# A decoder layer on one core: paired fills in the third layer, and an expert stage that prepares tokens and gates two groups of four tiles ahead

## The chip, the cores and the metric

The kernel runs on one core of a Trainium2 chip, as one program with one launch. The metric is the device time of that core in microseconds (us). The engines are named as the profile names them: PE (matrix products; PEld is its weight load), DVE (vector), ACT (scalar), POOL (GpSimd) and SP, whose queue issues all DMAs here.

## The reference, cut to what matters

Four sequences of 1024 tokens with 256 channels go through three blocks with a layer norm behind each. The first is a causal attention with a batch norm, the second a cross attention of eight heads. The change leaves both alone. The third block is where it works:

```python
q_in = _apply_rope(xh, sin, cos)                       # 16 heads of 16 channels
q, k, v = q_in @ Wq.T + bq, q_in @ Wk.T + bk, x @ Wv.T + bv
attn = softmax(causal(q k^T / 4))                      # 1024 x 1024 per head
x1 = layer_norm(x + (attn v) @ out_proj_w.T + out_proj_b, ln1_w, ln1_b)
gates = softmax(x1 @ gate_w.T + gate_b)                # 8 experts
top_gates, top_idx = the two largest of gates
moe_out = sum over the two chosen e of top_gates[e] * (x1 @ expert_w[e].T + expert_b[e])
y = layer_norm(x1 + moe_out, ln2_w, ln2_b)
x = layer_norm(x + y)
```

## The kernel before, in words

`build` calls four stages one after the other: `layer1`, `layer2`, `layer3_attention` and `experts`. They pass their results through DRAM. A stage consists of blocks; at the end of a block the engines meet.

Products of full fp32 precision are made by `mm3` (lines 77 to 83): each operand is split into a high part (written by ACT as fp32r) and a low part (made by DVE as the difference), and three fp32r products are summed in PSUM. So a "unit" of two 128-row halves of the contraction is six matmuls.

**Layer 3** works in 16 phases G, four for each sequence b (g = G mod 4), of four heads each. In a phase PE computes for its heads: the transposed scores (`scores`, L1544, with causal masks added by bf16 products, L1550), the product of their exponentials with V (`weighted`, L1564), and, one phase ahead, the *fills* (`fill`, L1510, masks L1518): untransposed scores of the next phase, whose row maxima DVE takes (`maxima`, L1763). The maxima are transposed (`transpose_maxima`, L1531), copied by ACT and sent by DMA into a spare row of the queries. A head has 16 channels; the three split products of a head are stacked to 48 rows, and two heads, p = 0 and p = 1, lie in the lower and the upper 64 rows of the array. In `scores` the two heads' matmuls are issued alternately, beginning with the half that the last fill did not use (`half_of_last`); in `fill` each half is an item of its own.

Beside that, a phase carries *extras*: at g = 1 the rotated and plain transposes and values of the next sequence, at g = 2 its first projections q and k (`qk`) and more values, at g = 3 the other projections, at g = 0 the output projection (`y`) and layer norm (`ln`) of the sequence before. All fills and extras go through a ring of three PSUM banks (`take`, L1458). `attention_order3` (L1160) writes one list of items by hand-set costs: fills and extras are spread over a phase, two insertion points for each of the 12 (chunk, key tile) steps. PE, ACT and DVE each walk through that list in order. `v` and `y` are items of one tile of 128 tokens each (`project_v`, `project_out`: six matmuls of 256 columns); `ln` is a DVE operation (`normalise`, L1796) that waits for the inverse root from POOL (L1705).

The queue of SP goes through its own loop (L1439): for each phase G `load_heads(G + 2)` (24 DMAs, which wait for the projections of these heads), `load_maxima(G + 1, 0)` (4 DMAs), stores and loads, `load_maxima(G + 1, 1)`. At the start DVE rotates the first chunk, and rotates the second when it comes to that chunk's transposes in the list (`first_rotation`, called in `rope_low`).

**Experts.** After a block that loads and splits the weights, a block of its own transposes the first 1024 tokens, splits them and makes the logits (`transposes_and_logits`, `high_parts`, `low_parts`, `logits_out`). Then a loop over the four sequences (`Fori`, L1945) holds one block. In it DVE first turns the logits of eight tiles into gates (L2030 to L2052). PE goes through 32 expert units (`expert_pair`: one tile, two experts, six matmuls of 512 columns) in a ring of six PSUM banks, transposes the gates after unit 3 (L1978) and adds the gated expert biases as a plain fp32 product of 8 rows (L1987). DVE scales each unit's result by its gate and adds it up (L2090, `e_done`), adds the bias product (L2099), takes the statistics of two layer norms (L2061 to L2067) and normalises (L2073). POOL makes the inverse roots (L2012) and the affine part and the residual (L2018 to L2024). At the end of the loop's body PE makes the transposes and the logits of the next sequence, in the banks of the last units. In the fourth turn it does so too, with the first sequence again.

Of the kernel before, what the change touches and what calls it, by code (L numbers as in the profile page):

```python
# [5 lines left out]
F32 = mybir.dt.float32  # L6
# [1153 lines left out]
def attention_order3():  # L1160

    def fills(G):
        side = []
        for n, (t, c, w, zs) in enumerate(FILLS):
            side += [(("fill", G, n, p), len(zs) * w / 0.96 + 110) for p in range(2)]
            if n == EARLY + 2:
                side.append((("mt", G, 0), 100))
        return side + [(("mf", G, 0), 100)]

    def values(b, c):  # L1170
        return [(("x", b, c, k), 700) for k in range(CT)] + [(("v", b, t), 500) for t in range(c * TPC, (c + 1) * TPC)]
# [7 lines left out]
    def output(b, chunks):  # L1179
        side = [(("ct", b, c, k), 700) for c in chunks for k in range(CT)]  # L1180
        tiles = [t for c in chunks for t in range(c * TPC, (c + 1) * TPC)]
        for i, t in enumerate(tiles):
            side.append((("y", b, t), 1500))
            if i >= 2:
                side.append((("ln", b, tiles[i - 2]), 500))
        return side + [(("ln", b, t), 500) for t in tiles[-2:]]
# [17 lines left out]
    for G in range(PHASES):  # L1204
# [15 lines left out]
        weight = [4 * min(CHUNK, (c + 1) * CHUNK - j * P) / 1.2 + 600 for _, c, j in mine]  # L1220
# [93 lines left out]
def layer3_attention(nc, io, x_prev, x_next):  # L1314

    with Scope(nc, "keep3") as keep:
# [5 lines left out]
                 bo=sb("bo", [P, C]), ln1w=sb("ln1w", [P, C]), ln1b=sb("ln1b", [P, C]), nhalf=sb("nhalf", [P, 1]),  # L1322
# [5 lines left out]
        with Scope(nc, "soft3") as s:  # L1328
# [13 lines left out]
            veps, rstd = s.sb("veps", [P, NT]), s.sb("rstd", [P, NT])  # L1342
# [11 lines left out]
            st_done, veps_done, rstd_done, ln_done, aff_w, aff_b, out_st = (  # L1354
                s.sem(n) for n in ("st_done", "veps_done", "rstd_done", "ln_done", "aff_w", "aff_b", "out_st"))
# [5 lines left out]
            for name in order:  # L1361
                if name[0] in ("x", "v", "r", "qk", "mt", "rt", "ct", "y", "fill"):
                    slots.append(name)
            acts = dves = 0
# [16 lines left out]
            def loaded(b):  # L1381

                return 16 * (b // XS_RING3 + (b % XS_RING3 > 0))

# [12 lines left out]
            with nc.Block(no_gpsimd_drain=True) as block:  # L1397
                @block.sync
                def _(sp):
# [57 lines left out]
                def _(pe):  # L1457
# [19 lines left out]
                    def transpose_rope(b, c, k):  # L1477
                        ps = take(("r", b, c, k))
                        pe.wait_ge(rope_done, CHUNKS * b + c + 1)
                        for t in range(TPC):  # L1480
                            last = nc.tensor.transpose(ps[:, t * P:(t + 1) * P], rope[:, t, k * P:(k + 1) * P], ident[:, :])
                        last.then_inc(slot_ps, 1)

                    def project_v(b, t):
                        ps = take(("v", b, t))
                        pe.wait_ge(dve_read, by_dve["x", b, t // TPC, CT - 1])
                        for k in range(CT):
                            last = mm3(nc, ps[:, 0:C], [z[:, k, t % TPC * P:(t % TPC + 1) * P] for z in xT],
                                       [z[:, k, 2 * C:3 * C] for z in W], k == 0, k == CT - 1)
# [10 lines left out]
                    half_of_last = [1]  # L1500

                    def fill(G, n, p):
                        t, c, wd, zs = FILLS[n]
                        ps = take(("fill", G, n, p))
# [3 lines left out]
                        rows = slice(HALF * p, HALF * p + 3 * D3)  # L1508
                        for i, z in enumerate(zs):
                            last = nc.tensor.matmul(ps[:, i * wd:(i + 1) * wd], qs[G % RING3][rows, z, t * P:(t + 1) * P],  # L1510
                                                    ks[G % RING3][rows, z, c * CHUNK:c * CHUNK + wd],
                                                    start=(i == 0), stop=(not diag and i == len(zs) - 1))
                        if diag:
                            part = ps[:, 0:len(zs) * wd].rearrange("p (z w) -> p z w", w=wd)
# [669 lines left out]
```

## Time and profile before

| | us |
|---|---|
| median of 3 runs (lowest, highest) | 2331.3 (2323.08, 2334.91) |
| time of the profiled execution | 2322.79 |
| span of the profiled execution, first to last instruction | 2321.0 |
| PE busy | 2079.0 (90%) |
| DVE busy | 1484.5 (64%) |
| ACT busy | 1128.0 (49%) |
| POOL busy | 346.2 (15%) |
| mean granted clock of PE | 0.924 |

The span is what the trace covers; 1.8 us of the execution's time lie around it. A busy engine is one with an instruction in flight, so a busy PE can still be waiting inside the modelled end of a matmul. The granted clock is 1 at PE's higher level and 0.5 at the lower; a mean between them says which part of a stretch was spent at which level.

### The profile page before, as it was taken

To read this page: it belongs to the slowest core of one execution; us is meant where nothing else is said; L and a number is where in the kernel's file an instruction comes from. 1 tells how busy PE (TensorE), PEld (TensorE's weight loads), DVE (VectorE), ACT (ScalarE), POOL (GpSimd) and SP (SyncE) were. 2 spreads that over 40 slices of the span, in tenths; PEclk is the share of its full clock that TensorE was granted. 3 is DMA by queue.
4 is the path that set the end of the run, shared out by engine and by line. 5 is a ranking of instruction groups with operands and counts; after the bars stand their busy time and mean duration, and the time that the engine had idled before them with its cause. 6 is when DMAs were issued, how large, how long until landed. Compare 5 with 4: busy or idle time off the path is not lost. (4 is left out here: it accounts for less than half of the span.)

```text
span 2321.0 us, 36752 instructions
## 1 busy us (share of the span) xinstructions
PE 2079.0 (90%) x13428; PEld 1581.2 (68%) x13428; DVE 1484.5 (64%) x3256; ACT 1128.0 (49%) x2012; POOL 346.2 (15%) x454
## 2 busy tenths in 40 slices
PE   8899869999999999999728999999999998399888
PEld 6788737888888888888615455555555554277777
DVE  1567646777767677676525665865865774377777
ACT  0344427867768677786412555554554556100000
POOL 0222200000000000000102110302210020233334
PEclk9899978999999999999956999998998999698888
DMA  4111030000000000000031311223122220211110
GB/s 141 55 49 43 28 102 10 10 8 12 19 1 19 1 19 10 1 10 1 32 86 29 73 25 32 43 52 55 29 47 47 37 47 1 97 46 46 54 54 18
DMA packets 71379, 86.54 MB, mean 37 GB/s; under 512 B 15209, under 2 KB 62385, under 8 KB 70961
## 3 DMA queue, kind: packets, MB, share of 16 engines
q1 hardware_dynamic: 70080, 83.64, 14.5%
q8 instruction: 103, 1.69, 0.3%
q10 hardware_dynamic: 1136, 0.73, 0.1%
q14 instruction: 60, 0.48, 0.1%
HBM read 42.12 MB, written 16.78 MB: 25 GB/s over the span
## 5 line engine op out<-in xcount | busy, mean ns | idle before, releaser
L1763 DVE TENSOR_REDUCE soft_mx<-soft_bank 128x1 f32<-128x512 f32 (+3 forms) x640 | 373.4, 629 | 153.9 <-PE soft_bank L1518 114.9
L1660 ACT ACTIVATE soft_pT<-soft_psS 128x1024 f32<-128x1024 f32 (+3 forms) x384 | 303.7, 811 | 182.9 <-PE soft_psS L1550 150.5
L1032 DVE TENSOR_TENSOR attn_pT<-attn_ring,attn_pT 128x512 fp32r<-128x512 f32 (+1 forms) x320 | 218.4, 683 | 134.2 <-ACT attn_pT L962 134.1
L1510 PE MATMUL soft_bank<-keep_ks,soft_qs 48*128 48x512 f32 (+3 forms) x768 | 240.1, 438 | 38.5 <-DMA keep_ks<-soft_qk 18.7
L962 ACT ACTIVATE attn_pT<-attn_ring 128x512 fp32r<-128x512 f32 (+1 forms) x320 | 193.9, 606 | 135.9 <-PE attn_ring L910 68.9
L1010 DVE TENSOR_REDUCE attn_nmax<-attn_psS 128x1 f32<-128x616 f32 x256 | 203.5, 795 | 56.3 <-PE attn_psS L83 54.5
L1544 PE MATMUL soft_psS<-soft_qs,keep_ks 49*128 49x512 f32 (+3 forms) x768 | 212.8, 423 | 22.5 <-DMA soft_qs<-soft_mT 14.5
L1510 PEld LDWEIGHTS soft_bank<-keep_ks,soft_qs 48*128 48x128 f32 x768 | 111.7, 197 | 160.2 <-DVE soft_mx L1763 80.1
L952 ACT ACTIVATE attn_prob<-attn_prob,attn_rinv 128x616 f32<-128x616 f32 x256 | 203.7, 831 | 0.0
L943 ACT ACTIVATE attn_prob<-attn_psS,attn_nmax 128x616 f32<-128x616 f32 x256 | 199.9, 785 | 5.6 <-DVE attn_nmax L1010 5.1
L910 PE MATMUL attn_ring<-keep_ident,attn_prob 128*128 128x128 f32 (+1 forms) x1280 | 191.2, 272 | 1.0 <-DVE attn_pT L1032 0.6
L910 PEld LDWEIGHTS attn_ring<-keep_ident,attn_prob 128*128 128x128 f32 (+1 forms) x1280 | 157.3, 138 | 27.9 <-DVE attn_pT L1032 1.7
L1564 PE MATMUL soft_psO<-soft_pT,keep_V 128*32 128x512 f32 (+3 forms) x1536 | 171.9, 521 | 0.0
L81 PE MATMUL attn_psS<-keep_K,attn_q 128*128 128x308 f32 x512 | 167.1, 326 | 3.0 <-ACT attn_prob L943 1.6
L83 PE MATMUL attn_psS<-keep_K,attn_q 128*128 128x308 f32 x512 | 156.3, 305 | 0.0
L82 PE MATMUL attn_psS<-keep_K,attn_q 128*128 128x308 f32 x512 | 156.2, 305 | 0.0
L81 PE MATMUL attn_psO<-attn_pT,keep_V 128*128 128x512 f32 (+1 forms) x320 | 147.3, 460 | 0.0
L1544 PEld LDWEIGHTS soft_psS<-soft_qs,keep_ks 49*128 49x128 f32 x768 | 103.9, 192 | 48.1 <-ACT soft_pT L1660 16.2
L83 PE MATMUL attn_psO<-attn_pT,keep_V 128*128 128x512 f32 (+1 forms) x320 | 126.3, 395 | 0.0
L82 PE MATMUL attn_psO<-attn_pT,keep_V 128*128 128x512 f32 (+1 forms) x320 | 126.0, 394 | 0.0
L2090 DVE SCALAR_TENSOR_TENSOR moe_acc<-moe_psE,moe_gate,moe_acc 128x256 f32<-128x256 f32 x224 | 95.6, 477 | 41.5 <-PE moe_psE L83 41.4
L851 POOL TENSOR_TENSOR attn_rstd<-attn_veps,keep_nhalf 128x1 f32<-128x1 f32 x32 | 17.7, 552 | 673.3 <-DVE attn_veps L1061 673.3
(286 smaller groups left out, 4563.3 us busy)
## 6 DMA issues: line engine op xcount, KB each, us to landing
soft_qs<-soft_qk SPq DMA_DIRECT2D x192, 64.0 KB, 2.3
keep_ks<-soft_qk SPq DMA_DIRECT2D x192, 64.0 KB, 2.4
x_layer<-attn_xn SPq DMA_DIRECT2D x12, 512.0 KB, 2.9
keep_xs<-x_layer SPq DMA_DIRECT2D x5, 1024.0 KB, 6.2
keep_x1s<-x_attended SPq DMA_DIRECT2D x5, 1024.0 KB, 5.4
keep_xns<-x_layer SPq DMA_DIRECT2D x5, 1024.0 KB, 7.8
fold_x_all<-in_x SPq DMA_DIRECT2D x4, 1024.0 KB, 13.4
keep_xT<-in_xT SPq DMA_DIRECT2D x4, 1024.0 KB, 6.4
```

Of the source, the lines that this page charges most:

```text
L81: nc.tensor.matmul(out, al, bh, start=start, stop=False)
L82: nc.tensor.matmul(out, ah, bl, start=False, stop=False)
L83: return nc.tensor.matmul(out, ah, bh, start=False, stop=stop)
L910: last = nc.tensor.transpose(bank[0:rows, t * P:(t + 1) * P], prob[:, u % 2 * TPC + t, j * P:j * P + rows], ident[:, :])
L943: nc.scalar.activation(prob[:, u % 2 * TPC + t, :].rearrange("p (a w) -> p a w", a=2), psS[n % 2][:, :, 0:JH], ACT.Exp, bias=nmax[:, n % N ...
L952: nc.scalar.activation(prob[:, u % 2 * TPC + t, :], prob[:, u % 2 * TPC + t, :], ACT.Copy, scale=rinv[:, n % NS:n % NS + 1]).then_inc(norm ...
L1010: nc.vector.tensor_reduce(nmax[:, n % NS:n % NS + 1], psS[n % 2][:, :, 0:JH], XY, ALU.max, negate=True).then_inc(max_done, 1)
L1032: nc.vector.tensor_tensor(pT[1][0:rows, g % PT_RING, :], ring[at["p", u, j] % RING][0:rows, :], pT[0][0:rows, g % PT_RING, :].bitcast(F32) ...
L1510: last = nc.tensor.matmul(ps[:, i * wd:(i + 1) * wd], qs[G % RING3][rows, z, t * P:(t + 1) * P], ks[G % RING3][rows, z, c * CHUNK:c * CHUN ...
L1544: last = nc.tensor.matmul(psS[z][:, p, 0:wd], ks[G % RING3][rows, z, j * P:(j + 1) * P], qs[G % RING3][rows, z, lo:lo + wd], start=True, s ...
L1660: nc.scalar.activation(pT[:, (2 * u + z) % 4, :, 0:wd], psS[z][:, :, 0:wd], ACT.Exp, scale=SCALE3).then_inc(exp_done, 1)
L1763: nc.vector.tensor_reduce(heads, bank[at[name] % RING3][:, 0:len(zs) * wd].rearrange("p (z w) -> p z w", w=wd), X, ALU.max).then_inc(dve_r ...
```

## The change: what it does

In layer 3: (1) A fill is one item for both heads. It takes two banks of the ring before its first matmul and issues the matmuls and masks of p = 0 and p = 1 alternately; `half_of_last` is gone. (2) `v` and `y` are items of two tiles, in one bank: twelve matmuls, one copy of 512 columns by ACT for `v`, one addition of 512 columns by DVE for `y`, and one inverse root for both. (3) `ln` is now a small product on DVE (`shifts`) and then two ACT operations (scale and bias), at the same place of the list. (4) At g = 2 SP issues `load_maxima(G + 1, 0)` ahead of `load_heads(G + 2)`. (5) Both first rotations stand at the head of DVE's program, the second in the tile `ctx`. (6) The hand-set costs of the list follow.

In the experts: one block in place of the first block and the loop. A pair of tiles is the step (16 pairs of eight units; `expert_unit` has the same six matmuls). Its ring has five banks, not six. Tokens are transposed by pairs in one bank (`psX`), and by groups of four tiles the logits are made the other way round (8 rows of 512 columns), transposed back, and turned into gates. This is spread among the expert units two groups ahead. The biases are one fp32r product of 24 rows (gates and biases split and stacked), copied by ACT and added to x1 by POOL (`begin`), which gives `acc` its first value. Both normalisations move from DVE to ACT, with `shifts` on DVE. `x1` and `x_prev` are double buffered by sequence. The load block has two small DMAs more and a split of the biases.

```diff
     def fills(G):
...
-            side += [(("fill", G, n, p), len(zs) * w / 0.96 + 110) for p in range(2)]
+            side.append((("fill", G, n), 2 * (len(zs) * w / 0.96 + 110)))
...
     def output(b, chunks):
...
+        for i, tt in enumerate(pairs):
+            side.append((("y", b, tt), 2000))
+            if i > 0:
+                side.append((("ln", b, tt - 1), 600))
+        side.append((("ln", b, pairs[-1]), 1500))
...
-                        if G + 2 < PHASES:
+                        if G + 2 < PHASES and g != 2:
                             load_heads(G + 2)
                         if G + 1 < PHASES:
                             load_maxima(G + 1, 0)
+                        if G + 2 < PHASES and g == 2:
+                            load_heads(G + 2)
...
+                        ps = [take(("fill", G, n, p)) for p in range(2)]
...
                         for i, z in enumerate(zs):
+                            for p in range(2):
+                                rows = slice(HALF * p, HALF * p + 3 * D3)
+                                last = nc.tensor.matmul(ps[p][:, i * wd:(i + 1) * wd], qs[G % RING3][rows, z, t * P:(t + 1) * P],
+                                                        ks[G % RING3][rows, z, c * CHUNK:c * CHUNK + wd],
+                                                        start=(i == 0), stop=(not diag and i == len(zs) - 1))
...
+                    def normalise(b, tt):
+                        act.wait_ge(shift_done, b * NT // 2 + tt + 1)
+                        for t in (2 * tt, 2 * tt + 1):
+                            x = xs[b % XS_RING3][:, t, :]
+                            nc.scalar.activation(x, x, ACT.Identity, bias=shift[:, t:t + 1], scale=rstd[:, t:t + 1]).then_inc(ln_done, 1)
...
+                    def shifts(b, tt):
+                        two = slice(2 * tt, 2 * tt + 2)
+                        dve.wait_ge(rstd_done, b * NT // 2 + tt + 1)
+                        nc.vector.scalar_tensor_tensor(out=shift[:, two], in0=mv[:, two, 0], scalar=-1.0, in1=rstd[:, two],
+                                                       op0=ALU.mult, op1=ALU.mult).then_inc(shift_done, 1)
...
+                    for c in range(CHUNKS):
+                        first_rotation(c)
...
+                    for i in range(PAIRS4):
+                        g, odd = divmod(i, 2)
+                        for u in range(UNITS4):
+                            expert_unit(i, u)
+                            if not odd and u in (0, 2) and g + 2 < QUADS4:
+                                transposes(2 * g + 4 + u // 2)
...
+                            if g + 1 < QUADS4 and (odd if g == 0 else not odd) and u == 1:
+                                gates_across(g + 1)
+                            if not odd and u == 3:
+                                biases(i + 1)
+                            if g + 2 < QUADS4 and (odd if g == 0 else not odd):
+                                if u == (3 if g == 0 else 5):
+                                    logits(g + 2)
+                                if u == (5 if g == 0 else 7):
+                                    logits_back(g + 2)
+                            if odd and u == 6 and g + 1 < QUADS4:
+                                biases(i + 1)
...
+                    for i in range(PAIRS4 + 1):
+                        g, odd = divmod(i, 2)
+                        if i >= 1:
+                            roots("moe", i - 1)
+                            affine(i - 1)
+                        if i + 1 < PAIRS4:
+                            begin(i + 1)
...
+                        if i >= 1:
+                            roots("out", i - 1)
...
+                    for i in range(PAIRS4):
+                        g, odd = divmod(i, 2)
+                        far = g + 2 < QUADS4
+                        for e in range(NE):
+                            expert(i, e)
+                            if not odd and far and e in (0, 2):
+                                low(i + 4 + e // 2)
+                            if i >= 1 and e == 1:
+                                shifts("moe", i - 1)
+                            if i >= 2 and e == 2:
+                                shifts("out", i - 2)
...
+                            if odd and far and e == (5 if g == 0 else 1):
+                                choose(g + 2)
+                            if odd and far and e == (7 if g == 0 else 4):
+                                gates(g + 2)
+                        if i >= 1:
+                            statistics("out", i - 1)
+                        statistics("moe", i)
```

On PE, four pairs are transposed and one group's logits are made ahead of the first unit; the first group's gates and biases follow after its second unit. `choose` is four MAX8, a subtraction and four index searches on DVE; `gates` is seven small DVE operations.

## Rows read from the trace of the kernel before

**Rows 1.** Busy time by stretch: from:to, length, PE, PEld, DVE, ACT, POOL, PE clock, DMA.

```profile
1271.50:1303.80 32.30, 29.82 (x298) 15.13 (x297) 21.85 (x40) 20.49 (x28) 0.00 (x0) 1.00 0.41 83
1347.00:1397.10 50.10, 44.64 (x381) 25.77 (x377) 30.88 (x55) 25.58 (x38) 13.15 (x12) 1.00 0.20 33
1397.10:1441.60 44.50, 42.76 (x343) 23.14 (x343) 25.18 (x47) 23.11 (x32) 0.00 (x0) 0.88 0.22 37
...
2019.00:2035.50 16.50, 12.36 (x64) 12.07 (x64) 2.90 (x5) 2.43 (x5) 0.04 (x1) 0.60 0.01 1
2035.50:2303.00 267.50, 248.50 (x1056) 197.22 (x1056) 204.24 (x680) 20.05 (x28) 97.00 (x134) 0.89 0.14 44
2303.00:2321.00 18.00, 11.51 (x65) 11.04 (x64) 12.33 (x40) 2.39 (x4) 5.40 (x6) 0.66 0.13 43
```

**Rows 2.** The chain that ended last, in time, in the fourth sequence's experts.

```profile
2257.93 0.87 PE moe_psB L1978 x8
...
2261.60 1.05 PE moe_psB L1987 x4
2262.66 0.43 PE moe_psE L81
2263.09 0.24 PE moe_psE L82
...
2274.05 1.06 PE moe_psB L1987 x4
```

**Rows 3.** DVE's groups of instructions, 2035 to 2321: shapes, count, busy, mean ns, idle before.

```profile
L2090 DVE SCALAR_TENSOR_TENSOR moe_acc<-moe_psE,moe_gate,moe_acc 128x256 f32<-128x256 f32 x224 | 95.6, 477 | 41.5 <-PE moe_psE L83 41.4
L2073 DVE TENSOR_SCALAR moe_acc<-moe_acc,moe_mv,moe_rstd 128x256 f32<-128x256 f32 x64 | 31.2, 523 | 0.6
L2061 DVE BATCH_NORM_STATS2 moe_stats<-moe_acc 128x6 f32<-128x256 f32 x64 | 23.8, 413 | 0.1
...
L1922 DVE TENSOR_TENSOR moe_xT<-moe_psE,moe_xT 128x512 fp32r<-128x512 f32 x16 | 11.1, 691 | 4.0 <-ACT moe_xT L1915 3.9
L2064 DVE BATCH_NORM_AGGREGATE moe_mv<-moe_stats 128x2 f32<-128x6 f32 x64 | 9.6, 173 | 0.0
...
L2033 DVE TENSOR_TENSOR moe_ex<-moe_lg,moe_top 128x64 f32<-128x64 f32 x4 | 4.3, 1070 | 0.1
...
L2042 DVE TENSOR_TENSOR moe_is<-keep_number,moe_idxf 128x64 f32<-128x64 f32 x4 | 0.9, 225 | 0.1
```

**Rows 4.** POOL's groups, 2035 to 2321.

```profile
L2012 POOL TENSOR_TENSOR moe_rstd<-moe_veps,keep_nhalf 128x1 f32<-128x1 f32 x64 | 42.9, 710 | 137.0 <-DVE moe_veps L2067 136.9
L2018 POOL TENSOR_TENSOR moe_acc<-moe_acc,keep_ln2w 128x256 f32<-128x256 f32 x24 | 18.5, 788 | 23.6 <-DVE moe_acc L2073 23.6
...
L2005 POOL COPY moe_xn<-keep_xns 128x2048 f32<-128x2048 f32 x4 | 7.6, 1890 | 52.9 <-POOLq L71 52.9
```

**Rows 5.** Waits of PE between 1222 and 1995: engine, line, waited for, total us, times, longest.

```profile
PE soft_psS L1544 <- DMA soft_qs<-soft_mT: 14.5, 4, 3.9
```

**Rows 6.** SP's queue around one of these waits, in time: start us, us, what it issues.

```profile
1377.90 1.80 SPq L1412 DMA_DIRECT2D soft_qs<-soft_qk  x3
...
1393.50 16.99 SPq L1419 DMA_DIRECT2D soft_qs<-soft_mT  x8
```

**Rows 7.** PE in time in layer 3, at the full clock: a fill pair, a fill alone.

```profile
1508.75 0.49 PE L1510 MATMUL soft_bank<-keep_ks,soft_qs 48*128 48x512 f32 x2
1509.09 0.40 PE L1544 MATMUL soft_psS<-soft_qs,keep_ks 49*128 49x512 f32 x2
...
1513.16 0.50 PE L1510 MATMUL soft_bank<-keep_ks,soft_qs 48*128 48x512 f32 x1
1513.59 0.66 PE L1474 MATMUL soft_bank<-keep_ident,keep_xs 128*128 128x128 f32 x4
```

**Rows 8.** Normalising on DVE (L1796, ns min/median/max), and ACT's form in layer 1.

```profile
L1796 DVE TENSOR_SCALAR keep_xs<-keep_xs,soft_mv,soft_rstd x32: 401/804/971, 1473.3 to 1988.7; 128x256 f32<-128x256 f32 x32
...
L529 ACT ACTIVATE keep_xn<-keep_xn,attn_shift,attn_rstd 128x256 f32<-128x256 f32 x16 | 9.5, 593 | 0.0
```

More of the change, by code:

```diff
@@ L1361, in layer3_attention @@
             for name in order:
-                if name[0] in ("x", "v", "r", "qk", "mt", "rt", "ct", "y", "fill"):
+                if name[0] in ("x", "v", "r", "qk", "mt", "rt", "ct", "y"):
                     slots.append(name)
+                elif name[0] == "fill":
+                    slots += [(*name, p) for p in range(2)]
             acts = dves = 0
@@ new lines, in gates_across, with biases @@
+                    def gates_across(g):
+                        pe.wait_ge(g3_lo, g + 1)
+                        for t in range(4):
+                            last = nc.tensor.transpose(psG[0:STACK, t * P:(t + 1) * P],
+                                                       gate3[:, t, :, :].bitcast(F32).rearrange("p s e -> p (s e)"), ident[:, :])
+                        last.then_inc(gT_ps, 1)
+                    def biases(i):
+                        pe.wait_ge(gT_done, i // 2 + 1)
+                        if i >= 1:
+                            pe.wait_ge(b_done, i)
+                        for z in range(2):
+                            last = nc.tensor.matmul(psB[:, z, :], gT[:, i // 2 % 2, columns(i, z)], eb[:, :], start=True, stop=True)
+                        last.then_inc(b_ps, 1)
@@ new lines, in normalise @@
+                    def normalise(kind, i):
+                        act.wait_ge(shift_done[kind], i + 1)
+                        for z in range(2):
+                            x = acc[:, i % (NT // 2), z, :]
+                            nc.scalar.activation(x, x, ACT.Identity, bias=shift[kind][:, i % 2, z:z + 1],
+                                                 scale=rstd[kind][:, i % 2, z:z + 1]).then_inc(ln_done[kind], 1)
+                    high(0)
+                    high(1)
+                    logits_out(0)
@@ L2036, in _ @@
+                        for t in range(4):
                             last = nc.vector.max_index(idx[:, t, :], top[:, t, :], lg[:, t, :])
[L2037 to L2042 removed]
@@ new lines, in statistics @@
+                    def statistics(kind, i):
+                        r, slot = i % 2, i % (NT // 2)
+                        done, each = (e_done, summed(i, NE - 1, 0) - 1) if kind == "moe" else (res_done, 2 * i)
+                        for z in range(2):
+                            dve.wait_ge(done, each + z + 1)
+                            nc.vector.bn_stats(stats[kind][:, r, z, :], acc[:, slot, z, :]).then_inc(st_done[kind], 1)
+                        for z in range(2):
+                            dve.wait_ge(st_done[kind], 2 * i + z + 1)
+                            last = nc.vector.bn_aggr(mv[kind][:, r, z, :], stats[kind][:, r, z, :])
+                        last.then_inc(ag_done[kind], 1)
+                        dve.wait_ge(ag_done[kind], i + 1)
+                        nc.vector.tensor_scalar(veps[kind][:, r, :], mv[kind][:, r, :, 1], EPS, None, ALU.add).then_inc(veps_done[kind], 1)
```

727 lines of the change are left out of this document (391 added, 336 removed).

## The prediction, on record before the result

> **What bounds the kernel now.** I read the busy time by stretch first, for the two stages that change. In layer 3 a phase without extras takes 32.3 us, PE busy for 29.8 of it at the full clock; with the extras of g = 2 it takes 50.1, and the g = 3 phase behind it runs at a mean clock of 0.88 [rows 1]. PE sets the pace, and what it loses are short waits. The expert loop takes 267.5 us, PE busy for 248.5 at a mean clock of 0.89, DVE for 204.2, POOL for 97.0, ACT for 20.1; a prologue of 16.5 stands ahead of it and a tail of 18.0 behind [rows 1]. Then the chain that ended last: it is PE almost throughout. The reader is to see its beat: a bias product (L1987) of 1.05 us, 48 expert matmuls, the next bias product 12.45 us after the first (2261.60 to 2274.05) [rows 2]. That is a pair of tiles. Sixteen of them are 199.2 us; the loop takes 267.5, so 68.3 us lie in what is done once for a sequence: block ends, gates, transposes, splits, logits, and the half clock after them.
>
> **The experts.** Between bias products 48 matmuls take 11.39 us (2262.66 to 2274.05). The first takes 0.43, the next 0.24 [rows 2]: a change of kind costs 0.2, and a matmul of 512 columns 0.234. The new step keeps the 48 matmuls. It loses the old bias product (-1.05) and gains, for each pair:
> - two bias matmuls of 256 columns at half of 0.234, and a change of kind: 0.4;
> - four transposes of 128 columns at 0.87 / 8 = 0.109 [rows 2], and a change: 0.6;
> - half a group's logits (six matmuls of 512 columns, 1.4, and a change: 0.8) and half of its eight small transposes (at 0.109 or less, two changes: 0.65): 1.45.
> So 12.45 - 1.05 + 2.45 = 13.85 us a pair, 221.6 for 16; four transposes and one group's logits (2.4 + 2.3) stand ahead of the first unit: 217. I add 6 us for half clock at the start (a stretch of some 12 us; the prologue has a clock of 0.60 [rows 1]) and 5 for waits on DVE: 228 in place of 267.5, **-39.5 us**.
>
> Is DVE hidden under 13.85? For a pair it has 16 scalings at 95.6 / 224 = 0.43 (6.8), four statistics at 0.37 and four aggregates at 0.15 (2.1), one split at 0.69, four tiny operations and half of 20 for the gates, at most 0.225 each (3.2) [rows 3]: 12.8. It is hidden with 1 us to spare. That is possible because the two normalisations (31.2 us in all) leave it. POOL has six affine operations at 0.77, a start of the sum twice as wide (1.5) and two roots at 0.67 [rows 4]: 7.5. ACT has four normalisations at 0.59 [rows 8] and three copies of like size: 4. Neither bounds. The ring of five banks (not six) holds 5 x 1.4 = 7 us of PE's work, against 2 to 3 us in which DVE does statistics: no cost. Nor do I price the stacked biases or the double buffers otherwise.
>
> The prologue: two small DMAs more at 0.6 each [rows 6], two pairs through transposes (0.9 at half clock), ACT (0.6), DVE (0.69) and their hops, one after the other since they share a bank (4.8), logits at half clock (2.8), copy and back (1.0), choosing (1.9), one more split and transposes (1.6): 13.3 in place of 16.5, **-3**. Tail: after the last unit come four scalings, two statistics sets, a root, a shift, ACT twice 0.6, six affine operations on POOL (4.6; DVE did the last ones before), statistics, root, shift, ACT again, the store: some 19 for 18.0, **+1**. Experts together: **-41**. Bounds: -52 (no waits, no half clock) and -20 (each PE interruption costs 0.6 instead of 0.2: 50 of them).
>
> **The queue of SP at g = 2.** PE waited four times, 14.5 us in all, up to 3.9, for maxima that come by DMA [rows 5]. The queue shows why: 24 head loads run from 1377.90 to 1393.50, and only then go the maxima [rows 6]; the g = 3 phase begins at 1397.1 and stays at 0.88 [rows 1]. The swap sends the maxima as soon as they are copied, ahead of the wait for the projections. It happens for three sequences: 3 x 3.6 (14.5 / 4) = 11. What is late next are the heads themselves: their last load is issued at 1393.5 as before, and the first fill of the next phase wants it at about that time, so 2 of the 3.6 come back: -5. At 0.88 a phase of 44.5 us loses 5.3; I take 2 of it back in each: **-11** together, bounds -27 and 0.
>
> **Fills.** Alone, a fill of 512 columns holds PE for 0.43 us (1513.16 to 1513.59); two of opposite halves hold it for 0.34 before the next scores begin (1508.75 to 1509.09) [rows 7]. So pairing pays, but the rows show pairs already: the two halves stand next to each other in the list and the scores begin with the other half. What is left is mostly the diagonal pieces, whose masks stand between the halves; 12 a phase at some 0.05 (an estimate, half of the 0.09 by which the pair is shorter than the single fill). Against it, an item now needs two of three banks before it starts, so PE waits for DVE where the first half could go alone, and the scores and products queued behind it wait too. I take -8 and +8: **0**, bounds -20 and +20.
>
> **Values, outputs, normalisations.** 16 changes of kind fewer for each of `v` and `y` at 0.2: **-6**. DVE loses 32 normalisations (median 0.804 us, though 0.401 when undisturbed [rows 8]), 24 us in all; on PE's path only what DVE kept waiting in the g = 0 phases: **-5**. ACT gains 32 x 0.59 = 19 us. It is busy for 20.5 of 32.3 in a bare phase [rows 1], so there is room; but it walks the list in order, and exponentials stand behind its wait for the shift: **+6**, bounds 0 and +37 (below). Both rotations up front: the second no longer waits for the first's transposes: **-3**.
>
> Layer 3 together: -11 + 0 - 6 - 5 + 6 - 3 = **-19**. Both stages: -60, from 2322.8 (span 2321.0 and 1.8 around it): 2262.8. The median of the runs is 8.5 above this execution and its lowest run equals it; I go half of that way up: **2267**.
>
> **Rivals.**
> - *POOL and DVE block each other in the experts.* A subtraction of 64 elements took 1.07 us while POOL copied for 1.89; its like took 0.225 [rows 3, 4]. The normalisation of layer 3 takes 0.804 in the median and 0.401 at best [rows 8]. In the new loop POOL is busy for over half of each pair, beside some 7.5 small DVE operations with inputs in SBUF (shifts, two epsilons, half of the gates'). If each waits for a whole POOL operation (0.8), DVE needs 12.8 + 6 = 18.8 us a pair and bounds: 16 x 5 = 80 us, **2345**, slower. It decides from 0.65 us each (17.6 a pair). Against: scalings, most of DVE's work, read PSUM and take 477 ns on the mean while POOL works; the 2 us that I expect (a wait for half an operation, half of the time) cost the 5 above. Chance 0.06. The Trainium skill ("SBUF — State Buffer", Who interferes with whom) has this as a rule: the shared port pair is an exclusive lock, and a DVE instruction with two SBUF inputs waits for a POOL instruction that reads SBUF until it is finished. The subtraction's 1.07 beside the copy agrees with it; the rival's price needs only the rows.
> - *ACT's normalisation holds up the exponentials.* The shift comes after the next pair's addition and statistics (2.1) and a root (0.6), and two ACT operations follow (1.2): 3.5 us at each of 16 places. If half of it reaches PE: +28 in place of +6, and with bank waits of +8: **2297**. For it: ACT's order; against: 12 us of slack in a bare phase. Chance 0.15.
> - *The extras of layer 3 lose their waits.* The g = 2 phase is 17.8 us longer than a bare one; its 24 + 24 matmuls and transposes are worth some 10.5. If fewer slots and a lighter DVE free most of the other 7, in nine phases 25 us more go: **2242**. Chance 0.2.
> - *The preparation isn't ahead.* If each group's chain (split, choose, gates, split gates, across, bias, start: some 7 us) were exposed as at the start, 7 groups give back 49: **2316**. Against: it starts two groups, 55 us, early. Chance 0.06.
>
> **How the numbers follow.** Forecast 2267 with 0.53 (its own range 2250 to 2285). The range 2235 to 2305 takes in the second and third of the rivals. Half a per cent is about what a measurement of this kernel can tell from no change, here 11.7 us: faster is below 2319.6, so the forecast, those two and most of the last are faster, 0.91; 0.04 same; 0.05 slower.
>
> **What would show it.** Experts: 128 units in about 228 us without gaps over 2 us on PE, at full clock after the start; a pair every 13.9 us; DVE 11 to 13.5 busy in each. Layer 3: no wait of L1544's for the maxima at the g = 3 phases, a shorter wait of the first fill for its heads. Wrong if a pair takes over 16 us, if exponentials wait behind `ln`, or if the fills' wait for DVE grows by more than 1 us a phase.

## The result and the profile after

| | before | after |
|---|---|---|
| median (lowest, highest), four runs of each, us | 2329.0 (2323.08, 2334.91) | 2273.0 (2266.94, 2278.61) |
| ratio of the medians, 95% interval | | 0.9759 (0.9721 to 0.9798) |
| time and span of the profiled execution | 2322.79, 2321.0 | 2275.92, 2274.1 |
| layer 3, from its first scores to its last product with V | 701.0 | 708.2 |
| prologue of the experts | 16.5 | 12.4 |
| expert loop | 267.5 | 223.1 |
| tail | 18.0 | 18.1 |

The forecast was 2267, so the total came out within its range. Where it came from did not. Of the 46.9 us between the two spans the experts gave 48.4 (44.4 in the loop, 4.1 in the prologue, -0.1 in the tail), where 41 were forecast. Layer 3 started 6.0 earlier and took 7.2 longer: it gave nothing where 19 were forecast. (The medians lie 56 apart; the profiled execution of the kernel before was its fastest.)

Busy time by stretch of the changed kernel, columns as in [rows 1]: layer 3, a g = 2 and a g = 3 phase, the first steps of the experts, their loop, their tail.

```profile
1265.50:1973.70 708.20, 614.44 (x5620) 321.92 (x5620) 444.58 (x837) 384.57 (x547) 100.03 (x108) 0.92 0.22 40
1343.50:1390.40 46.90, 41.18 (x374) 22.09 (x374) 29.45 (x53) 25.24 (x36) 8.41 (x10) 0.96 0.17 28
1390.40:1431.30 40.90, 36.30 (x358) 19.30 (x356) 28.66 (x49) 22.95 (x32) 4.79 (x3) 1.00 0.29 48
...
2020.50:2032.90 12.40, 7.33 (x27) 4.03 (x27) 3.23 (x16) 2.47 (x4) 0.00 (x0) 0.50 0.51 170
...
2032.90:2256.00 223.10, 216.21 (x952) 161.46 (x950) 166.73 (x587) 59.71 (x118) 105.77 (x143) 0.98 0.11 36
2256.00:2274.10 18.10, 0.07 (x1) 0.00 (x0) 4.99 (x21) 3.17 (x6) 6.23 (x9) 0.57 0.09 29
```

The same view of layer 3 in the kernel before:

```profile
1271.50:1972.50 701.00, 650.25 (x5617) 361.60 (x5620) 456.34 (x874) 374.96 (x533) 104.45 (x119) 0.96 0.22 41
```

Two things are to be seen. In the loop PE is busy for 216 of 223 us at a clock of 0.98 (0.89 before, [rows 1]). In layer 3 PE is busy for 36 us less than before, and the stretch is not shorter: in place of busy time there is waiting and half clock (a mean of 0.92 over 708 us is 113 us at the lower level; 0.96 over 701 was 56).

The beat of the experts, PE in time (start us, us; it answers [rows 2]): the bias matmuls of three pairs, the first and last of which are two pairs apart.

```profile
2124.59 0.50 PE L2005 MATMUL moe_psB<-keep_eb,moe_gT 24*128 24x256 f32 x2
...
2133.70 0.49 PE L2005 MATMUL moe_psB<-keep_eb,moe_gT 24*128 24x256 f32 x2
...
2151.63 0.50 PE L2005 MATMUL moe_psB<-keep_eb,moe_gT 24*128 24x256 f32 x2
```

Two pairs take 27.04 us, 13.5 each; the forecast had 13.85. PE stands idle for 6.9 us in the loop: 4.9 in its first 45 us, for the preparation of tokens and gates, and 2.0 later, in two waits of 0.8 and 1.2 us for tokens that come by DMA. DVE's and POOL's groups (they answer [rows 3, 4]):

```profile
L2262 DVE SCALAR_TENSOR_TENSOR moe_acc<-moe_psE,moe_gate,moe_acc 128x256 f32<-128x256 f32 x256 | 110.8, 477 | 52.7 <-PE moe_psE L83 44.8 <-POOL moe_acc L2175 6.2
...
L2175 POOL TENSOR_TENSOR moe_acc<-moe_bias,keep_x 128x512 f32<-128x512 f32 x16 | 20.7, 1294 | 24.3 <-ACT moe_bias L2083 24.3
```

A scaling takes 477 ns as before. DVE's scalings wait 44.8 us for PE, which they also did before (41.4, [rows 3]); that PE bounds is seen from its own 216 of 223 us. DVE is busy for 166.7 us in the loop, 10.4 a pair, less than the 12.8 of the forecast.

Waits of PE in layer 3 (engine, line, waited for, total us, times, longest; the last line answers [rows 5]):

```profile
PE soft_bank L1520 <- DVE soft_mx L1784: 78.5, 124, 1.8
PE soft_psS L1555 <- ACT soft_pT L1680: 8.4, 19, 1.0
...
PE soft_psS L1555 <- DMA soft_qs<-soft_mT: 2.0, 1, 2.0
```

The waits for maxima by DMA fell from 14.5 us to 2.0. In their place stands the first line: the fills wait 78.5 us for the maxima on DVE, 8.8 before. SP's queue (start us, us, what it issues) shows the swap that [rows 6] lacked:

```profile
1350.01 20.93 SPq L1426 DMA_DIRECT2D soft_qs<-soft_mT  x8
1375.74 1.79 SPq L1419 DMA_DIRECT2D soft_qs<-soft_qk  x3
...
1390.41 1.85 SPq L1419 DMA_DIRECT2D keep_ks<-soft_qk  x3
```

The maxima are out before the first head load, and the last head load is issued at 1392, as late as before. PE waited for heads 1.7 us in all of layer 3, in the three g = 3 phases.

### The profile page after: what moved, and what is told of

Same layout as the page of the kernel before. It is cut to its first block and busy times, and to the rows that moved or that the text cites. A ratio compares the mean times of both kernels' runs of the same rounds, so it can differ in the third digit from the quotient of the medians.

```text
span 2274.1 us, 36337 instructions
## 1 busy us (share of the span) xinstructions
PE 1984.8 (87%) x13220; PEld 1479.6 (65%) x13220; DVE 1424.8 (63%) x3108; ACT 1181.0 (52%) x2121; POOL 349.1 (15%) x450
## 5 line engine op out<-in xcount | busy, mean ns | idle before, releaser
L1520 PE MATMUL soft_bank<-keep_ks,soft_qs 48*128 48x512 f32 (+3 forms) x768 | 162.5, 443 | 101.6 <-DVE soft_mx L1784 79.5
L1520 PEld LDWEIGHTS soft_bank<-keep_ks,soft_qs 48*128 48x128 f32 x768 | 75.8, 198 | 213.7 <-DVE soft_mx L1784 147.2
L1575 PE MATMUL soft_psO<-soft_pT,keep_V 128*32 128x512 f32 (+3 forms) x1536 | 183.6, 553 | 2.3 <-ACT soft_pT L1680 2.3
L1555 PE MATMUL soft_psS<-soft_qs,keep_ks 49*128 49x512 f32 (+3 forms) x768 | 159.9, 424 | 11.1 <-ACT soft_pT L1680 8.4
L2262 DVE SCALAR_TENSOR_TENSOR moe_acc<-moe_psE,moe_gate,moe_acc 128x256 f32<-128x256 f32 x256 | 110.8, 477 | 52.7 <-PE moe_psE L83 44.8
L926 PE MATMUL attn_ring<-keep_Wout,attn_outT 128*128 128x256 f32 x512 | 115.3, 379 | 0.9 <-DVE attn_outT L1048 0.9
```

The lines of the kernel that those rows point to most:

```text
L1520: last = nc.tensor.matmul(ps[p][:, i * wd:(i + 1) * wd], qs[G % RING3][rows, z, t * P:(t + 1) * P], ks[G % RING3][rows, z, c * CHUNK:c * C ...
```

## The experiments

Each kernel was timed in five rounds beside the kernel before. A difference between two kernels is the difference of their ratios times 2330, with both intervals combined. The changed kernel stands in them with the ratio of its second timing, 0.9766. It was timed on another chip than the kernels from the normalisation on, so differences to those hold as far as the kernel before is the same yardstick on both.

**The changed kernel again, and layer 3 of before with the new experts.**

> The changed kernel unchanged, beside the next three on one chip, as their yardstick. Every theory: 2273 us, within the 2267 to 2279 seen so far.

> Layer 3 of the kernel before, experts of the changed one. Theory A (the experts carry the whole gain; in layer 3 the parts that gain and those that lose cancel): 2273 to 2276, since the stretch from the first score of layer 3 to its last product took 701.0 us before and 708.2 after, of which 6 to 7 are an earlier start. Theory B (the forecast's sum: layer 3 gives 19 of the 60): 2329 - 41 = 2288. Experts' loop as in the changed kernel, 223 us.

The first has no edit. The second has attention_order3 and layer3_attention of the kernel before, that is, the whole diff of layer 3 reversed, of which these are the first and the last lines:

```diff
-            side.append((("fill", G, n), 2 * (len(zs) * w / 0.96 + 110)))
+            side += [(("fill", G, n, p), len(zs) * w / 0.96 + 110) for p in range(2)]
...
-                    for c in range(CHUNKS):
-                        first_rotation(c)
+                    first_rotation(0)
```

Measured: 2276.7 (ratio 0.9766, 0.9734 to 0.9798) and 2276.3 (0.9771, 0.9739 to 0.9803). Theory A holds: all that the change does to layer 3 is worth -1 us, give or take 11. The new experts alone carry the result: 53 ± 7 by this ratio. The open question is what in layer 3 eats the forecast's 19.

**Where the banks of a fill are taken.**

> The changed kernel with its fills as they were before: one item for each half, one bank each, masks behind each half; all else of the change stays. Theory A1 (the paired item, which takes two of three banks before its first matmul, gives back what the rest of layer 3 wins: PE's waits of the fills for the maxima on DVE grew from 8.8 us before to 78.5 after): these waits fall to some 10 us, the half-clock stretches in the phases 9, 11 and 13 (61 us after, 13 before) go, and the time falls by 10 to 20: 2253 to 2263. Theory A2 (pairing is neutral, the other parts of layer 3 are worth nothing together): 2273. Theory A3 (pairing wins some 8 to 20 and the other parts lose as much, the normalisation on ACT above all): 2281 to 2293.

```diff
-            side.append((("fill", G, n), 2 * (len(zs) * w / 0.96 + 110)))
+            side += [(("fill", G, n, p), len(zs) * w / 0.96 + 110) for p in range(2)]
...
-                        ps = [take(("fill", G, n, p)) for p in range(2)]
+                        ps = take(("fill", G, n, p))
```

> The changed kernel, but a fill takes the bank of its second half only behind the first matmul of its first half. Theory A1a (it is the wait for two banks ahead of any matmul that costs): of the 78.5 us of waits for DVE's maxima, each 0.63 us in the mean, the 0.2 to 0.4 us of the first half's matmul lie under each, so 25 to 40 us of waits go, and 8 to 15 us of time: 2258 to 2265. Theory A1b (DVE's maxima set the pace of the fills wherever the bank is taken): the wait moves to the second half, and the time stays at 2273 within 4.

```diff
-                        ps = [take(("fill", G, n, p)) for p in range(2)]
+                        ps = [take(("fill", G, n, 0))]
...
+                                if i == 0 and p == 1:
+                                    ps.append(take(("fill", G, n, 1)))
```

Measured: single halves 2280.3 (0.9804, 0.9769 to 0.9839), +9 ± 11 against the changed kernel; late bank 2267.1 (0.9732, 0.9697 to 0.9766), -8 ± 11. With single halves the waits for maxima went to 2.9 us, as A1 said, and no time was won: A1 falls, though it had the largest number in the profile on its side. With the late bank they went to a fifth; below them, layer 3 of the same execution by columns as in [rows 1]:

```profile
PE soft_bank L1522 <- DVE soft_mx L1786: 15.8, 52, 0.8
```

```profile
1262.80:1968.60 705.80, 657.34 (x5617) 346.43 (x5620) 440.70 (x837) 385.31 (x547) 100.15 (x108) 0.90 0.22 40
```

63 us of waiting removed, -8 ± 11 of time. The second line shows the rest: PE is busy for 657 us, 43 more than in the changed kernel (614) with the same matmuls, some 14 of it by the lower mean clock (0.90 for 0.92). So most of the waiting became busy time, and the 36 us by which the changed kernel's PE is busy less than before can't be read as work saved. Pairing itself is not shown to win or to lose.

**The normalisation on ACT.** In the changed kernel a pause stood at the start of the g = 1 phases. ACT, then PE (start us, us, the engine's idle time before it and its releaser), then the busy time of two stretches around the pause:

```profile
1479.79 0.38 ACT L1680 ACTIVATE soft_pT<-soft_psS 128x256 f32<-128x256 f32 x1 [2.32 <-PE soft_psS L1561]
1482.37 1.09 ACT L1647 ACTIVATE keep_xs<-keep_xs,soft_shift,soft_rstd 128x256 f32<-128x256 f32 x2 [2.20 <-DVE soft_shift L1821]
1483.37 1.27 ACT L1680 ACTIVATE soft_pT<-soft_psS 128x256 f32<-128x256 f32 x2
```

```profile
1483.88 0.79 PE L1555 MATMUL soft_psS<-soft_qs,keep_ks 49*128 49x512 f32 x2 [1.04 <-ACT soft_pT L1680]
```

```profile
1482.20:1483.80 1.60, 0.64 (x12) 0.36 (x10) 1.43 (x4) 1.43 (x4) 0.72 (x1) 1.00 0.00 0
1483.80:1490.60 6.80, 6.56 (x48) 3.10 (x48) 2.25 (x6) 4.84 (x7) 4.20 (x6) 0.50 0.01 2
```

ACT stands idle for 2.2 us for a shift, with exponentials in its list behind it; the scores that want their bank wait 1.04 us, and the next 6.8 us run at the lower level of the clock.

> The changed kernel, but the last normalisation of each of three sequences stands one quad (some 4 us) later in the order, in the g = 1 phase, behind the exponentials that it stood ahead of. Theory C (ACT waits for that shift with the next phase's exponentials behind it; PE pauses 1.0 to 1.6 us ahead of the first scores of the g = 1 phase, and behind each such pause the clock falls to half: 55 us of half clock in the phases 5, 9 and 13, where the kernel before has 7): the pause goes and most of the half clock with it, 3 us of pauses and 12 to 20 of clock: 2253 to 2262. Theory D (the half clock comes from something else, the many shorter waits of the fills): 3 us less at most, 2270 to 2277, and over 40 us of half clock stay in these phases.

```diff
+        late = ("ln", b - 1, NT // 2 - 1)
+        if g == 0:
+            side = [z for z in side if z[1] != late]
+        if g == 1 and b > 0:
+            side = sorted(side + [(0.06, late)], key=lambda z: z[0])
```

Measured: 2279.7 (0.976, 0.9716 to 0.9804), no change. But the pause of 1.03 us was still there, so this run tested the wrong item: the exponentials wait behind the last but one normalisation, whose shift stands on DVE behind the addition, statistics and maxima of the last pair. It says nothing against C. Nor does the kernel with the edits of this one and of the late bank, 2268.3 (0.9732, 0.969 to 0.9773), the time of the late bank alone:

> The changed kernel with both edits: the second bank of a fill taken behind the first half's first matmul, and the last normalisation one quad later. With the late bank alone 2267 was measured, at a half clock of 65 us in the phases 5, 9 and 13. Theory C: the two add up, 2267 - 15 = 2247 to 2256. Theory D: 2264 to 2268.

Two other kernels take the wait away, one by moving the work, one by moving only its place on ACT:

> The changed kernel with both normalisation operations of a pair on DVE again (one with two scalars each, no shift), in the same places of the order. Theory C: the pause ahead of the g = 1 phases shrinks to what DVE's wait for the root costs the fills; half clock there falls from 55 to under 25: -8 to -14, less 24 us more of DVE work of which some 5 reach PE: 2263 to 2270. The forecast's sizes (ACT's normalisation costs 6, DVE's relief gives 5): 2272 to 2276. Theory D: 2276 to 2282, since the fills wait longer for DVE.

```diff
-                    does = {"x": x_high, "r": rope_high, "v": v_out, "qk": qk_high, "mt": maxima, "s": exps, "ct": ctx_high,
-                            "ln": normalise}
+                    does = {"x": x_high, "r": rope_high, "v": v_out, "qk": qk_high, "mt": maxima, "s": exps, "ct": ctx_high}
...
-                        nc.vector.scalar_tensor_tensor(out=shift[:, two], in0=mv[:, two, 0], scalar=-1.0, in1=rstd[:, two],
-                                                       op0=ALU.mult, op1=ALU.mult).then_inc(shift_done, 1)
+                        for t in (2 * tt, 2 * tt + 1):
+                            x = xs[b % XS_RING3][:, t, :]
+                            nc.vector.tensor_scalar(x, x, mv[:, t, 0:1], rstd[:, t:t + 1], ALU.subtract, ALU.mult).then_inc(ln_done, 1)
```

> The changed kernel, but ACT does each normalisation of the first three sequences three exponentials later than its place in the order; DVE's shifts stay in their places. Theory C2 (what the normalisation costs on ACT is that exponentials stand behind its wait for a shift, in all 12 places and not only the last one): the pause of 1.0 us ahead of each g = 1 phase goes, ACT's wait for the shift falls from 23 us to under 10 (8.1 of it in the tail), and the time is that with the normalisation on DVE or less: 2255 to 2264. Theory K (ACT's 19 us more of work cost, wherever they stand): 2270 to 2279.

```diff
+                    held = []
...
-                        if what in does:
+                        if what == "ln" and which[0] < B - 1:
+                            held.append([which, 3])
+                        elif what in does:
                             does[what](*which)
+                        if what == "s" and held:
+                            held[0][1] -= 1
+                            if held[0][1] == 0:
+                                normalise(*held.pop(0)[0])
```

Measured: on DVE 2259.6 (0.9707, 0.9663 to 0.975), -14 ± 13; on ACT but later 2263.5 (0.9709, 0.9683 to 0.9735), -13 ± 10. The same work on the same engine, three exponentials later, gives what taking it off ACT gives (the two are 0.5 ± 12 apart): it is the place in ACT's order that costs, and K, by which the work itself costs, falls. ACT's waits for the shift, first the changed kernel, then the one with the later place:

```profile
ACT keep_xs L1647 <- DVE soft_shift L1821: 23.0, 15, 8.1
```

```profile
ACT keep_xs L1647 <- DVE soft_shift L1828: 11.0, 3, 8.1
```

The 12 us taken from ACT are 3 us of PE's waits for exponentials (8.4 to 5.3). Where the rest lies is seen in the g = 1 phases of the second, third and fourth sequence, here of the kernel with the later place (those of the changed kernel stand at the end of this document):

```profile
1489.50:1534.60 45.10, 38.66 (x370) 20.68 (x369) 28.84 (x53) 26.64 (x39) 15.18 (x15) 0.92 0.36 83
1677.50:1723.90 46.40, 40.16 (x368) 21.63 (x368) 28.78 (x53) 26.67 (x39) 15.19 (x15) 0.89 0.28 58
1860.90:1897.40 36.50, 32.45 (x326) 15.80 (x325) 25.28 (x48) 22.46 (x32) 7.48 (x11) 0.91 0.36 74
```

The three take 128 us, and with the normalisation on DVE 131; the changed kernel's took 143 in both of its profiled executions. They ran 24 and 30 us at the lower level, against 55 and 54. So in these executions the gain is mostly half clock in these phases, as C had it, though C's "under 25" was missed on DVE. That rests on two executions on either side, and half clock varies from one to the next.

**SP's order at g = 2.**

> The changed kernel with SP's order at g = 2 as before: the loads of the heads two phases on go ahead of the maxima of the next phase. Forecast: the swap was worth 11: 2284 to 2288, and the four waits of the scores for the maxima by DMA come back (13 to 15 us). Theory E (all that the g = 2 and g = 3 phases gained, 5.0 and 2.9 us in the mean of two executions of either kernel, times three, comes from the swap): 2297. Theory F (heads come late then and take it back): 2273 to 2277.

```diff
-                        if G + 2 < PHASES and g != 2:
+                        if G + 2 < PHASES:
                             load_heads(G + 2)
                         if G + 1 < PHASES:
                             load_maxima(G + 1, 0)
-                        if G + 2 < PHASES and g == 2:
-                            load_heads(G + 2)
```

> Layer 3 of the kernel before with one edit, SP's new order at g = 2, and the experts of the changed kernel. Without the edit this was 2276. Theory G (the swap is worth some 30 in layer 3, as its undoing in the changed kernel showed with +34, and the other parts of the change in layer 3 lose as much again): 2242 to 2250. Theory H (the forecast's size: 11): 2262 to 2267. Theory I (the swap pays only together with the paired fills, whose waits it keeps out of the half clock): 2270 to 2276. Under G the phases of g = 2 fall from 51.2 to some 46 us and those of g = 3 from 46 to 40.5, and those of g = 0 and g = 1 stay at 50 and 44.

This one on layer 3 of the kernel before:

```diff
-                        if G + 2 < PHASES:
+                        if G + 2 < PHASES and g != 2:
                             load_heads(G + 2)
                         if G + 1 < PHASES:
                             load_maxima(G + 1, 0)
+                        if G + 2 < PHASES and g == 2:
+                            load_heads(G + 2)
```

Measured: undone in the changed kernel 2310.2 (0.9876, 0.982 to 0.9932), +26 ± 15; done alone 2262.8 (0.969, 0.9653 to 0.9727), -19 ± 11 against layer 3 of before. A g = 2 and a g = 3 phase, without the swap in the changed kernel and then with the swap alone:

```profile
1344.40:1396.40 52.00, 41.34 (x376) 22.13 (x372) 30.73 (x55) 25.25 (x36) 13.09 (x12) 0.96 0.19 32
1396.40:1444.20 47.80, 44.56 (x352) 23.18 (x352) 25.95 (x46) 23.30 (x32) 0.00 (x0) 0.79 0.21 34
```

```profile
1346.30:1392.20 45.90, 44.05 (x377) 25.50 (x376) 30.14 (x54) 25.19 (x37) 9.69 (x11) 1.00 0.19 32
1392.20:1432.20 40.00, 38.34 (x347) 21.08 (x346) 26.25 (x48) 23.22 (x33) 3.53 (x2) 1.00 0.28 46
```

With the heads first PE waits 4.9 us once, and the phase behind runs at a mean of 0.79; with the maxima first there is no half clock in either phase. One swap of two calls in a queue is the best part of the change in layer 3, and by its interval it may be worth all that the forecast gave to the whole of it. G's time of 2242 to 2250 was not met, H's of 2262 to 2267 was; the phases came out as G had them. In the profiled executions the six phases of g = 2 and g = 3 of the first three sequences took 34 us less than in layer 3 of before (292 to 258). In the same execution the g = 2 phase of the last sequence, which the swap does not touch, lost 11.5 of that (34.5 before):

```profile
1877.80:1923.80 46.00, 44.73 (x324) 21.79 (x320) 25.25 (x47) 21.00 (x28) 0.00 (x0) 0.67 0.01 2
```

A wait of 0.66 us for exponentials stands ahead of 41 us at the lower level there; the same wait of 0.67 in layer 3 of before was followed by none. The two fastest executions of the swap alone, 2245.3 and 2248.1, are where G had them. The two readings of the swap, 19 and 26, do not differ by more than their intervals.

**Combinations.** The first has the swap on layer 3 of the kernel before and, beside it, the changed kernel's paired fills with the late bank; the second has the changed kernel with the edits of the late bank and of the normalisation on DVE. Their diffs are those above.

> As the kernel with the swap alone, but with the paired fills, whose second bank is taken behind the first half's first matmul; values, outputs and normalisations as in the kernel before. If pairing with a late bank pays by itself (in the changed kernel it won 9.7 against the early bank, and the early bank some 4 against single halves): 8 to 14 below the kernel with the swap alone. If what it wins goes into half clock: within 4 of it.

> The changed kernel with the late second bank and with the normalisations on DVE. Each alone gave 2267 and 2259.6. If they add up (theory J: two separate losses, PE's wait for a second bank and ACT's exponentials behind the normalisation): 2247 to 2254. If both act through the same half clock behind phase g = 0: 2256 to 2262.

Measured: 2274.1 (0.9744, 0.9717 to 0.9771), +13 ± 11 against the swap alone; 2249.3 (0.966, 0.9635 to 0.9685), -25 ± 9 against the changed kernel. J's adding up fits the changed kernel (-8 and -14 alone), but the other theory is not excluded: against the normalisation on DVE alone it is -11 ± 12. It has the lowest median of all, 1.1% under the change as it was made. The first number says that what the late bank wins there does not carry over: the same late pairs cost 13 in the layer 3 of before. Its profiled execution shows where, in the g = 1 phase of the second sequence:

```profile
1481.20:1536.90 55.70, 52.91 (x367) 27.50 (x366) 30.09 (x57) 25.61 (x37) 14.45 (x14) 0.69 0.29 67
```

Four us into each of the three g = 1 phases behind the first a fill waits 1.28 us for the bank of its second half, and 31, 24 and 27 us at the lower level follow; the three take 152 us. With the swap alone the wait at that place is 0.78 us, 0 to 3 us at the lower level follow it, and the three take 125. Why the same wait is longer with pairs stays open.

## Why the prediction was right, and where it was not

- *Experts, -41:* right in mechanism, too small in size. Loop -44.4 (forecast -39.5): PE bounds, 13.5 us a pair for 13.85, and the 5 us set aside for waits on DVE were not needed behind the start. Prologue -4.1 (forecast -3), tail +0.1 (+1). The interruptions of PE are in the chain at 0.43 to 0.59 us, about as priced (start us, us):

```profile
2124.66 0.43 PE moe_psB L2005 x2
...
2131.78 0.59 PE moe_psX L1976 x4
```

- *SP's queue, -11:* right in mechanism, too small: -19 ± 11 alone and 26 ± 15 when undone. The step that failed is the 2 us of clock for each phase: with the swap alone the g = 3 phases went from 48.9, 44.3 and 45.0 us to 40.0 each, with no half clock left. The other term, that of each 3.6 us 2 come back through late heads, did not come there at all: PE waited for no heads. In the changed kernel it came in another form. PE waited for heads up to 0.9 us in a phase, and in each of its two profiled executions one g = 3 phase of three, the one with the longest such wait, took 46 us with 14 at the lower level, the others 40 to 41 with none.
- *Fills, 0:* the forecast's zero stands (pairing -9 ± 11), but by much larger numbers: 36 us of PE's busy time in layer 3 gone, 70 us of waits on DVE come, where the text had 8 on each side. Its own sign of error, a fill's wait for DVE grown by more than 1 us a phase, came (4.4 a phase), and it was the wrong sign to set: with 63 us of these waits removed the time moved by -8 ± 11.
- *Normalisations, "ACT gains ... +6" and DVE's relief, -5:* this step failed. Together they cost +14 ± 13, not +1, and the place in ACT's list alone +13 ± 10. The text named the mechanism, exponentials behind a wait for the shift, and set it as a sign of being wrong, which came; the second rival priced it at +28 if half of it reached PE. About half of that came true, in the layer that the forecast had gaining.
- *Rotations, -3:* right, by the trace. PE's transposes of the second chunk began 7.0 us behind those of the first before, and 3.7 us behind them in the changed kernel (second chunk, before and after):

```profile
1192.13 1.97 PE L1481 MATMUL soft_bank<-keep_ident,soft_rope 128*128 128x128 f32 x8 [5.01 <-DVE soft_rope L1742]
```

```profile
1187.77 1.97 PE L1490 MATMUL soft_bank<-keep_ident,soft_ctx 128*128 128x128 f32 x8 [1.76 <-DVE soft_ctx L1764]
```

- *Values and outputs, -6:* not shown by themselves. The kernel with normalisation on DVE, which has them, the rotations and the paired fills, stands at +4 ± 13 against the swap alone; the forecast's -9 for values, outputs and rotations, with fills at 0, is the edge of that interval.
- *Layer 3 in all:* -1 ± 11 measured against the forecast's -19. The steps named, -19 for the swap, +4 for what the normalisation on DVE has beside it, +14 for the normalisation, add up to this -1 because each kernel is compared with the one before it; that is no second measurement. The swap gave some 8 more than forecast; the normalisations took 13 and the rest 13 more. The experts gave 7 (traces) to 12 us (runs) more than forecast. So the total came within its range partly by luck, a loss of 18 in one stage against a gain in the other: a total within its range does not show that its terms were.
- *Rivals:* the preparation was ahead (behind the loop's first 45 us PE waited only 2.0 us, for tokens by DMA); layer 3's phases of g = 2 did lose some 5 us each, but through the queue. The lock of POOL and DVE is there, and small. POOL, then DVE (start us, us), in the loop:

```profile
2120.17 1.43 POOL L2154 TENSOR_TENSOR moe_acc<-moe_acc,keep_ln2w 128x256 f32<-128x256 f32 x2 [1.61 <-ACT moe_acc L2089]
...
2122.95 1.43 POOL L2162 TENSOR_TENSOR moe_acc<-moe_acc,keep_xn 128x256 f32<-128x256 f32 x2
```

```profile
2121.24 0.38 DVE L2248 SCALAR_TENSOR_TENSOR moe_shift_out<-moe_mv_out,moe_rstd_out 128x2 f32<-128x2 f32 x1
...
2123.70 0.72 DVE L2215 CAST moe_idxf<-moe_idx 128x32 f32<-128x32 uint32 x1
```

The shift of two elements and the cast of 32 both end within 0.05 us of the end of a POOL operation that was running when they started (2121.60 and 2124.38); the same shift and cast with no POOL operation beside them take 0.15 and 0.17. The Trainium skill ("SBUF — State Buffer", Who interferes with whom) has the shared port as an exclusive lock, for an operation with two SBUF inputs and also for a cast in a mode with two ports; both cases agree with it. Over the loop it comes to some 6 us of DVE's time (16 shifts at 0.375 for 0.15, five casts at 0.72 for 0.17), 0.4 a pair where the rival needed 6: the 16 shifts of the other normalisation (0.15 each) met no POOL operation.

## What to carry to other kernels

In an engine that works through one list, the place of an instruction that waits is priced by what stands behind it, not by its own duration: here 19 us of ACT's work cost 13 ± 10 us less when done three exponentials later, with no work taken from ACT; two calls swapped in a DMA queue gave 19 ± 11. Waiting that a profile adds up is not time to be won: 63 us of PE's waits for a bank went, the time moved by -8 ± 11, and 43 us came back as busy time. Sum a forecast by stage and check each stage against the trace, even when the total fits.

## What was not expected of the hardware

Executions of one kernel spread by up to 30 us, and their order is nearly that of the mean granted clock: without the swap 2286.8 at 0.925 and 2316.3 at 0.910; with the swap alone 2245.3 at 0.942 and 2267.6 at 0.929; the normalisation on DVE 2256.8 at 0.935 and 2273.4 at 0.924. Between kernels it does not order them: the late bank ran at 0.918 to 0.928 and was no slower than the changed kernel at 0.922 to 0.929. The same instructions in the same order, behind a pause of the same length, fell to the lower level for very different times. The g = 1 phases of the second, third and fourth sequence in the changed kernel, in one execution and in another (columns as in [rows 1]):

```profile
1482.20:1528.00 45.80, 38.73 (x372) 20.83 (x370) 28.33 (x53) 27.07 (x40) 13.38 (x12) 0.93 0.36 82
1665.90:1716.30 50.40, 43.41 (x372) 22.35 (x370) 28.31 (x53) 27.07 (x40) 13.40 (x12) 0.83 0.26 54
1858.40:1904.80 46.40, 41.74 (x328) 19.22 (x326) 25.27 (x48) 23.55 (x33) 5.73 (x8) 0.67 0.28 58
```

```profile
1486.00:1537.80 51.80, 44.92 (x368) 23.86 (x368) 28.26 (x53) 27.06 (x40) 13.40 (x12) 0.80 0.32 72
1678.60:1732.40 53.80, 47.53 (x371) 24.99 (x367) 28.24 (x53) 27.06 (x40) 13.41 (x12) 0.75 0.25 50
1868.90:1906.70 37.80, 32.60 (x324) 15.77 (x324) 25.14 (x48) 23.05 (x33) 5.74 (x8) 0.91 0.35 71
```

At the start of each the scores waited 1.03 to 1.05 us. The third of them took 46.4 us in one execution and 37.8 in the other: a single profile says little of the price of such a phase, and only the timed rounds do.
